# Row maximum of attention scores: two 512-key chunks per step, each contracted over 64 rows in its own half of TensorE

## The diff under test

The chunks are taken in twos. Two matmuls, each with 64 rows of weights and of keys, fill both aux banks: one uses the partitions of the head's own half, with `keys_full`, the other those of the other half, with `keys_hi`, which now lies there. Both contract the rounded queries with the rounded keys alone; the keys' remainder no longer enters the maximum. One reduction reads both banks (128x1024), and the first matmul of a pair waits until both banks are free, where it waited for one. Operands of the second score product (`keys_hi`, `queries_lo`) change halves, and the row that carries the maximum changes with them. The first 16 reductions of the kernel (L670, L899) are as they were.

```diff
         other = [slice(DH, P), slice(0, DH)]
-        max_row_at = [DH, 0]
+        max_row_at = [0, DH]
...
         ident = sb("ident", [P, P])
-        chunk_max = sb("chunk_max", [P, 2, HALF])
+        chunk_max = sb("chunk_max", [P, 2, HALF // 2])
         row_max = sb("row_max", [P, 2, T // 2])
...
             return ps[:, AUX + k % 2, :]
+
+        both_aux = ps[:, AUX:AUX + 2, :].rearrange("p b c -> p (b c)")
...
-                for dst, rows, part in ((keys_full, own, 0), (keys_full, other, 1), (keys_hi, own, 0),
-                                        (queries_hi, own, 2), (queries_hi, other, 2), (queries_lo, own, 3)):
+                for dst, rows, part in ((keys_full, own, 0), (keys_full, other, 1), (keys_hi, other, 0),
+                                        (queries_hi, own, 2), (queries_hi, other, 2), (queries_lo, other, 3)):
                     copy_rows(e, dst, rows, part)
...
-            def chunk_of_max(u, k, b, i):
+            def chunk_of_max(u, b, i):
                 ve.wait_ge(aux_full, u + 1)
-                nc.vector.tensor_reduce(chunk_max[:, b, i:i + 1], aux(k), AX.X, ALU.max).then_inc(aux_free, 1)
+                nc.vector.tensor_reduce(chunk_max[:, b, i // 2:i // 2 + 1], both_aux, AX.X, ALU.max).then_inc(aux_free, 2)
                 if i == HALF - 1:
                     ve.wait_ge(aux_free, u + 1)
                     nc.vector.tensor_reduce(row_max[:, b, :],
-                                            chunk_max[:, b, :].rearrange("p (t c) -> p t c", c=plan.chunks),
+                                            chunk_max[:, b, :].rearrange("p (t c) -> p t c", c=plan.chunks // 2),
                                             AX.X, ALU.max).then_inc(row_max_ready, 1)
...
             nc.vector.tensor_reduce(row_max[:, 0, :],
-                                    chunk_max[:, 0, 0:HALF // 2].rearrange("p (t c) -> p t c", c=plan.chunks // 2),
+                                    chunk_max[:, 0, :].rearrange("p (t c) -> p t c", c=plan.chunks // 2),
                                     AX.X, ALU.max).then_inc(row_max_ready, 1)
             write_row(12, 12)
-            for i in range(EARLY):
-                chunk_of_max(13 + i, 13 + i, 1, i)
+            for i in range(1, EARLY, 2):
+                chunk_of_max(13 + i, 1, i)
             lo_step(0, 0)
...
                     e, b, i = args
-                    chunk_of_max(u, k, b, i)
+                    if i % 2:
+                        chunk_of_max(u, b, i)
                 elif kind == "max_row":
...
-            def chunk_scores(u, k, e, b, i):
+            def pair_of_scores(u, k, e, b, i):
                 t, c = b * (T // 2) + i // plan.chunks, i % plan.chunks
-                pe.wait_ge(aux_free, u - 1)
-                nc.tensor.matmul(aux(k), queries_hi[e][:, t * P:(t + 1) * P], keys_full[e][:, c * CH:(c + 1) * CH],
-                                 start=True, stop=True).then_inc(aux_full, 1)
+                pe.wait_ge(aux_free, u)
+                for j, (keys, rows) in enumerate(((keys_full, own[e]), (keys_hi, other[e]))):
+                    nc.tensor.matmul(aux(k + j), queries_hi[e][rows, t * P:(t + 1) * P],
+                                     keys[e][rows, (c + j) * CH:(c + j + 1) * CH],
+                                     start=True, stop=True).then_inc(aux_full, 1)
...
             pe.wait_ge(rest_in[0], 32)
-            for i in range(EARLY):
+            for i in range(0, EARLY, 2):
                 if i == EARLY // 2:
                     pe.wait_ge(max_in[0], 16)
                     for n in range(2):
                         scores_chunk(n, n, 0)
                         scores_chunk(n, n, 1).then_inc(scores_ready, 1)
-                chunk_scores(13 + i, 13 + i, 0, 1, i)
+                pair_of_scores(13 + i, 13 + i, 0, 1, i)
...
                         pe.wait_ge(head_in[e], p * 64 + (64 if e == 1 else 128))
-                    chunk_scores(u, k, e, b, i)
+                        pe.wait_ge(rest_in[e], p * 32 + (32 if e == 1 else 64))
+                    if i % 2 == 0:
+                        pair_of_scores(u, k, e, b, i)
                 elif kind == "max_row":
```

More of the change, by code:

```diff
@@ L327, in _ @@
             copy_rows(0, queries_hi, other, 2)
-            copy_rows(0, queries_lo, own, 3)
+            copy_rows(0, queries_lo, other, 3)
             for c in range(4):
@@ L335, in _ @@
                                  staged[own[0], part, cols].bitcast(F32)).then_inc(first_in if c < 3 else head_in[0], 16)
-            copy_rows(0, keys_hi, own, 0)
+            copy_rows(0, keys_hi, other, 0)
             sp.wait_ge(head_set[1], HEAD_SETS)
```

## The computation

```python
x = x + layernorm(attn(layernorm(x)))
x = x + layernorm(ffn(layernorm(x)))

def attn(x):
    q, k, v = heads(x @ W_w.T + W_b)               # 16 heads, 2048 x 64
    dots = einsum('bhik,bhjk->bhij', q, k) * 64 ** -0.5
    out = einsum('bhij,bhjk->bhik', softmax(dots, axis=-1), v)
    return merge(out) @ out_w.T + out_b
```

## The kernel as it stood

| quantity | before |
|---|---|
| time, median of 3 runs (lowest to highest) | 1707.44 us (1706.9 to 1711.56) |
| span of the profiled execution | 1702.1 us |
| PE busy | 1606.3 us, 94% |
| DVE busy | 1464.1 us, 86% |
| ACT busy | 1167.0 us, 69% |
| chain that ended last | PE 80%, DVE 6% |
| matmuls of the maximum's chunks (L844) | x992, mean 398 ns |
| their reductions (L640), 128x512 | x992, 659.4 us, mean 685 ns |
| `probs_lo` (L658), 128x1024 | x512, 662.4 us, mean 1294 ns |
| PE idle at L844 for DVE's `chunk_max` | 24.5 us |

### Its profile

One profiled execution on the slowest core, in us unless ns is written; L12 is line 12 of the kernel. 1 busy time (PEld: TensorE's weight loads), 2 busy tenths in 40 slices (PEclk: granted clock), 3 DMA queues, 4 the chain that ended last, 5 costly groups with the idle time before them and its releaser, 6 DMA issues.

```text
span 1702.1 us, 23156 instructions
## 1 busy us (share of the span) xinstructions
PE 1606.3 (94%) x6982; PEld 1204.4 (71%) x6982; DVE 1464.1 (86%) x1955; ACT 1167.0 (69%) x1192; POOL 179.0 (11%) x109
## 2 busy tenths in 40 slices
PE   4799999999999999999999999999999999999986
PEld 2477677777777677777777767777777767777753
DVE  6889798888988888988988979887989879989767
ACT  2377677676777667777777767767677767777852
POOL 5000000000110001000010001100011001100025
PEclk8899999999999999999999999999999999999998
DMA  3332525034262413425241342623234251432220
GB/s 92 74 31 9 81 8 86 5 41 47 8 89 9 77 6 46 51 9 81 7 85 6 32 56 8 89 8 76 7 30 66 8 81 4 78 54 7 7 7 25
DMA packets 28230, 67.75 MB, mean 40 GB/s; under 512 B 12080, under 2 KB 17840, under 8 KB 22064
## 3 DMA queue, kind: packets, MB, share of 16 engines
q1 hardware_dynamic: 28080, 65.96, 32.2%
HBM read 5.78 MB, written 1.05 MB: 4 GB/s over the span
## 4 chain that ended last, share of the span: by engine, by line
PE 80%; DVE 6%; SPq 4%; issue 4%; DMA 3%; ACT 1%; POOL 0%; DVEq 0%; POOLq 0%; ACTq 0%
PE ps L870 12%; PE ps L868 12%; PE ps L869 12%; PE ps L859 12%; PE ps L844 12%; PE ps L860 12%; SPq L286 4%; PE ps L820 3%; DMA sums<-numer 3%; DVE chunk_max L640 2%; PE ps L827 2%; PE ps L836 2%; DVE chunk_max L670 1%; DVE staged L608 1%; PE ps L992 1%
## 5 line engine op out<-in xcount | busy, mean ns | idle before, releaser
L507 ACT ACTIVATE probs<-ps 128x1024 f32<-128x1024 f32 x512 | 525.4, 1026 | 417.6 <-PE ps L860 387.4
L658 DVE TENSOR_TENSOR probs_lo<-probs,probs_hi 128x1024 fp32r<-128x1024 f32 x512 | 662.4, 1294 | 104.4 <-ACT probs_hi L512 85.2
L640 DVE TENSOR_REDUCE chunk_max<-ps 128x1 f32<-128x512 f32 x992 | 659.4, 685 | 46.0 <-PE ps L844 45.2
L512 ACT CAST probs_hi<-probs 128x1024 fp32r<-128x1024 f32 x512 | 537.4, 1050 | 16.2
L859 PE MATMUL ps<-queries_hi,keys_full 128*128 128x512 f32 x1024 | 427.6, 418 | 7.1 <-issue 7.1
L844 PE MATMUL ps<-keys_full,queries_hi 128*128 128x512 f32 x992 | 394.5, 398 | 24.8 <-DVE chunk_max L640 24.5
L868 PE MATMUL ps<-probs_hi,values_hi 128*128 128x512 f32 x1024 | 412.3, 403 | 2.5 <-DVE probs_lo L658 2.2
L870 PE MATMUL ps<-probs_lo,values_hi 128*128 128x512 f32 x1024 | 406.1, 397 | 0.0
L869 PE MATMUL ps<-probs_hi,values_lo 128*65 128x512 f32 x1024 | 405.0, 396 | 0.0
L860 PE MATMUL ps<-queries_lo,keys_hi 128*128 128x512 f32 x1024 | 405.0, 395 | 0.0
L870 PEld LDWEIGHTS ps<-probs_lo,values_hi 128*128 128x128 f32 x1024 | 193.5, 189 | 98.5 <-issue 1.6
(11 more groups left out here) (72 smaller groups left out, 488.6 us busy)
## 6 DMA issues: line engine op xcount, KB each, us to landing
queries_hi<-staged SPq DMA_DIRECT2D x32, 512.0 KB, 9.2
keys_full<-staged SPq DMA_DIRECT2D x30, 512.0 KB, 6.0
queries_lo<-staged SPq DMA_DIRECT2D x16, 512.0 KB, 9.4
keys_hi<-staged SPq DMA_DIRECT2D x16, 512.0 KB, 8.5
recip<-recip SPq DMA_DIRECT2D x32, 256.0 KB, 11.1
wp<-in_w_pair_dram SPq DMA_DIRECT2D x8, 257.0 KB, 3.1
staged<-in_x_dram SPq DMA_DIRECT2D x4, 256.0 KB, 3.9
keys_full<-staged SPq DMA_DIRECT2D x8, 128.0 KB, 2.9
```

The costliest lines, as they stand in the source:

```text
L507: nc.scalar.activation(probs[:, n % 2, :].rearrange("p (b c) -> p b c", c=CH), st(n), ACT.Exp, scale=SCALE).then_inc(probs_ready, 1)
L512: nc.scalar.copy(probs_hi[:, n % 4, :], probs[:, n % 2, :]).then_inc(hi_ready, 1)
L640: nc.vector.tensor_reduce(chunk_max[:, b, i:i + 1], aux(k), AX.X, ALU.max).then_inc(aux_free, 1)
L658: nc.vector.tensor_tensor(probs_lo[:, n % 4, :], probs[:, n % 2, :], probs_hi[:, n % 4, :].bitcast(F32), ALU.subtract).then_inc(lo_ready, 1)
```

## Forecast, written ahead of the run

TensorE was taken to set the pace. Two switches (0.4 us) less at most 0.23 us saved gave +0.17 us for each of 496 pairs, +84 us, 1791 us; the prediction was 1785 us, range 1645 to 1835 us.

## Timing with the edit

Change in run time: +6.1%.

The changed kernel takes 1814.59 us (median of 4 runs, 1805.57 to 1817.73) against 1707.17 us before, 107 us more: a ratio of 1.0607, 95% interval 1.0575 to 1.0639. The profiled execution has a span of 1811.0 us, 108.9 us over that of before.

A forecast was written before the change was run, and what follows sets the result against it.

The forecast's parts named there:

- The two halves run at once, and that saves one slot of 0.23 us: TensorE, 496 pairs: if both 64-row matmuls run at the same time, each pair saves 0.23 us, 114 us in all.
- Each switch between 128-row and 64-row work costs about 0.2 us, drain and an unhidden load: TensorE: each shape switch costs about 0.1 us drain plus 0.1 us unhidden load; a pair has two, 0.4 us.
- The strongest case for a faster kernel: TensorE: 64-row tiles switch without drain, weights load ahead; eleven slots, 2.54 us a step, 1640 us; any gain over 0.3%: 0.33.
- A net of +0.17 us for a pair: TensorE: two switches, 0.4 us, against at most 0.23 us saved: +0.17 us a pair, 496 times, +84 us.
- The wait for both banks adds little, since VectorE has 2.51 us of work in a step of 2.95: TensorE before each pair: waiting for both banks adds little, as VectorE has 2.51 us of work in a 2.95 us step.
- VectorE gets 56 us shorter and this doesn't count: VectorE: 496 two-bank reductions take 603 us where single ones took 659 us, 56 us less, off the path.

## Afterwards

### Why the prediction held, and where its sum was wrong

The forecast was slower, 1785 us in a range of 1645 to 1835; measured were 1814.59 us, +107 us. The direction and the range held, but one of the two terms of the sum was much too large and the wait that was left out of it was the main loss.

Step lengths below are from the start of one exponential to the next. A plain step has nothing but scores, values and chunks of the maximum in it; a busy one also has a projection, an output product, a value product or the turned maximum in it or just ahead of it, each of which goes through one of the same two banks.

**The two halves run at once, and that saves one slot of 0.23 us: right.** In the trace both 64-row matmuls start at 1104.51. With both put into the same half a plain step took 3.18 us where it took 2.96, and the kernel 1901.16 us. The Trainium skill, "TensorE: Matmul & The Clock Gate", Part 3 (Packing small matmuls), has matmuls in distinct row groups start about 4 ns apart; this trace agrees, with starts that are equal, or 0.01 us apart, at its resolution of 10 ns.

**Each switch between 128-row and 64-row work costs about 0.2 us, drain and an unhidden load: right, although read from 1-row matmuls.** In the changed kernel the starts around a pair are 0.32, 0.42 and 0.34 us apart where they are 0.23 otherwise, 0.39 us for two switches. With 64-row chunks put unpaired into the kernel before, each had its own two switches, a plain step took 3.57 us where it took 2.78, and the kernel 2043.07 us. The Trainium skill, "TensorEngine Tiling (Array Packing)", Key Properties, says that changing the tiling mode drains TensorE; by that rule there is a loss at each change and none between the two matmuls of a pair, and the trace agrees. The strongest case for a faster kernel, 64-row work that switches without a drain and has its weights loaded ahead (1640 us, just outside the stated range), falls by the same starts.

**A net of +0.17 us for a pair: right for a plain step, wrong as a sum.** Plain steps went from 2.78 to 2.96 us, +0.18. The prediction took that 496 times, 84 us. But against the kernel that pairs two full 128-row matmuls (1789.9 us) the 64-row shape and its halves add only 25 us: a plain step 0.17 us, while a busy step takes 0.13 us less (3.86 against 3.99). There TensorE waits for VectorE in any case, and most of the switches' cost goes into that wait; this is inferred from step lengths and was not followed wait by wait. Two serial 64-row matmuls in one half against two serial full ones show it: the switches lengthen a plain step by 0.39 us (3.18 against 2.79), but a busy one by 0.08 us (4.07 against 3.99). The halves at work at once then give back 0.22 us in a plain step (to 2.96) and 0.21 in a busy one (to 3.86).

**The wait for both banks adds little, since VectorE has 2.51 us of work in a step of 2.95: the step that failed.** It is most of the loss. With full matmuls in pairs, so without any switch of shape, the kernel took 1789.9 us, +82 us. With nothing added to the kernel before but the stricter wait, on every first of two chunks, matmuls and reductions as they were, it took 1789.42 us, +81 us. The argument compared sums of work and so held in plain steps only, where those two kernels take 2.79 us against 2.78. In busy steps they take 3.99 and 3.91 us against 3.51: there the other bank holds a projection or a product that VectorE releases late. At 788.15 us in the changed kernel VectorE begins to read a projection for 0.75 us, and TensorE is idle 0.64 us until it ends; before, the chunk started while VectorE read. One such step of the kernel before shows the overlap that was to be lost: a chunk started together with VectorE's reading of the other bank (both at 745.91).

**VectorE gets 56 us shorter and this doesn't count: right in kind, the size somewhat large.** Its busy time fell by 42 us, from 1464.1 to 1422.0 us, and its idle time ahead of the maximum's reductions rose from 46.0 to 138.2 us.

So the cause of the 107 us: the wait for two free banks where one was enough, worth 81 us when it is added alone, and the 64-row shape, whose two switches of together 0.39 us outweigh the slot of 0.23 us that it saves, worth another 25 us on top of the pairing. The predicted 84 us of net switches and almost no wait came near the total by luck: one term was some 60 us too large and the other some 80 too small.

### What to carry to other kernels

Running two small matmuls in two halves of the array saves one slot, 0.23 us here, and the way in and out of that shape costs 0.4 us when 128-row work stands on both sides; by these numbers it takes two such pairs in a row, if the second adds no loss of its own, before the shape pays at all (an estimate, 2 x 0.23 against 0.4 us). Before two alternate buffers are joined into one, look at who else uses them: a balance of busy times says nothing about a step in which another unit holds the second buffer, and the price is read from the steps in which work of other kinds shares the buffers. Moving the joined work in program order has to be checked against every neighbour that uses the same buffers: with the pair placed three value matmuls later, one wait shrank by 19 us, but the pair came to stand right behind the output and value products and close ahead of the projections, and the kernel took 1890.38 us, 76 us more.

### What the runs showed of the hardware

The 64-row and the 1-row shape cost the same to enter and leave: 0.39 us for a pair of 64 rows in the changed kernel, and at the end of the kernel before 0.10 + 0.19 + 0.10 us for two 1-row matmuls (0.96, 1.05 and 0.99 us for pieces that took 0.86, 0.86 and 0.89 us with no switch). In both the load of the new shape's weights begins only 0.06 to 0.07 us before the recorded end of the last matmul (at 1104.51, with L865 recorded to 1104.58), while with full 128-row pairs the load begins with the matmul ahead of it (at 1103.98, that one at 1103.97). Leaving costs twice: the load of the first 128-row matmul starts with it, at 1104.93, and the matmul behind it follows after 0.34 us and not 0.23. All windows of 10 us that were read between 400 and 1410 us show a granted clock of 1.00, the upper of its two levels (2.4 GHz), before the change and after it, and its means over the profiled executions are 0.982 and 0.981, so the loss isn't one of clock.
